# The last 512 tokens in two chunks of 256, the first load in halves, two chunks' values copied beside the rotation

## The edit

The last chunk of 4 tiles becomes two of 2. A chunk of 2 tiles puts two key blocks of 256 columns into one score tile of 512, so a full quad is made of 8 matmuls instead of 4. `LATE_LOCAL` follows the number of chunks, from 1 to 2. The first 512 tokens are loaded in two halves from two queues, and the loads of the weights are counted by three semaphores instead of one. The copies of the values out of PSUM are items of their own (`vals`); for the global values of chunk 0 and the local values of the last chunk they stand in chains beside the rotation, for all others between the projections as before. ScalarE may take steps of the last local chunk ahead of the exponentials at the end. The ranks and assumed times of the model have other values. The diff, cut:

```diff
 WIN = 32
 FF = 352
 
-SIZES = (4, 4, 4, 4)
+SIZES = (4, 4, 4, 2, 2)
 NC = len(SIZES)
 FIRST = [sum(SIZES[:c]) for c in range(NC)]
...
-JOB_BANK, JOB_SLACK = 6, 1.77
+JOB_BANK, JOB_SLACK = 6, 1.54
...
+VALUES_ASIDE = (("global", 0), ("local", NC - 1))
+PATIENCE = {"start": 0.27, "middle": 0.11, "tail": 0.29}
+RANK = {"weights": 0.56, "vals": 0.25, "turns": 0.2, "between": 1.09, "post": 1.78, "final": 1.99, "local": 2.83,
+        "local_last": 0.3, "keys_soon": 0.17, "keys": 3, "ffn_late": 2.24, "ffn": 1.69, "downs_held": 1.39,
+        "downs": 3, "qk": 0.41, "qk_early": 2.84, "pv": 3, "pv_single": 1.41, "pv_lag": 2.88}
+RANK_TAIL = {"vals": 2.22, "turns": 1.75, "between": 0.18, "post": 1.86, "final": 2.06, "local": 2.73,
+             "local_last": 0.1, "ffn_late": 2.63, "ffn": 2.63, "downs_held": 0.1, "downs": 0.93, "qk": 1.67,
+             "qk_early": 0.93, "pv": 1.69, "pv_single": 1.74, "pv_lag": 0.86}
+HELP_SLOW = 0
+SAME_MODE, SCORES_AHEAD, PV_HOLD = 2.58, 2.57, 0
 PE_LATE = 0.23
-HELP_LATE, HELP_BUSY = -0.22, 1.23
...
-FFN_FROM, FFN_TO = 76.59, 118.77
-BLOCK_PACE, KEYS_LEAD = 1.43, 97.94
-X_LOADED = (4.8, 5.6, 6.3, 7.0)
-WEIGHTS_LOADED, FFN_LOADED = 7.0, 9.0
+FFN_FROM, FFN_TO = 132.54, 106.33
+BLOCK_PACE, KEYS_LEAD = 2.01, 114.65
+X_LOADED, HALF_LOADED = (4.4, 5.6, 6.3, 7.0), 4.6
+LATENT_LOADED, WEIGHTS_LOADED, FFN_LOADED = 5.0, {"w_q": 5.9, "w_local": 7.2}, 9.0
 
...
 
 def prep(k, c):
-    items = [("norm", k, c), ("turn_x", k, c)] + [("proj", k, c, i) for i in range(n_proj(c))]
-    if k == "local":
-        items.append(("projv", c))
+    halves = range(n_proj(c))
+    items = [("norm", k, c), ("turn_x", k, c)]
+    if (k, c) in VALUES_ASIDE:
+        items += [("proj", k, c, i) for i in halves]
+    else:
+        items += [x for i in halves for x in (("proj", k, c, i), ("vals", k, c, i))]
+        if k == "local":
+            items.append(("projv", c))
     return items + [("rope", k, c)] + [
...
     keys = [x for c in range(NC) for x in prep("global", c) + [("xn", c)]]
-    keys[1:1] = [("w_turn",), ("w_q",), ("w_up",)]
+    weights = [("w_turn",), ("w_q",), ("w_up",)]
...
-    return {"key_roots": roots["global"], "value_roots": roots["local"], "turns": [], "between": between, "post": post, "local": local, "keys": keys, "ffn": ffn, "downs": downs, "final": final}
+    aside = {f"values_{k}": [("vals", k, c, i) for i in range(n_proj(c))] + [("projv", c)] * (k == "local")
+             for k, c in VALUES_ASIDE}
+    return {**aside, "weights": weights, "key_roots": roots["global"], "value_roots": roots["local"], "turns": [], "between": between, "post": post, "local": local, "keys": keys, "ffn": ffn, "downs": downs, "final": final}
 
...
-        return [(one(n * (QC + KC)), (), act(n * (QC + KC)))] + [(0.19, (), act(32) + 0.09)] * n
+        return [(one(n * (QC + KC)), (), act(n * (QC + KC)))]
+    if kind == "vals":
+        return [(0.19, (), act(32) + 0.09)] * min(2, SIZES[item[2]] - 2 * item[3])
...
-        waiting = self.next_block < RG * len(self.quads) and self.scores_left(t) < JOB_SLACK
+        waiting = self.rank is RANK and self.next_block < RG * len(self.quads) and self.scores_left(t) < JOB_SLACK
...
+                if q.kind == "global":
+                    ready = max([ready] + [self.seen("DVE", ("vals", "global", chunk_of(p.v), (p.v - FIRST[chunk_of(p.v)]) // 2))
+                                           for p in q.pieces[0]])
+                else:
+                    ready = max(ready, self.seen("DVE", ("projv", q.c)))
...
+        if self.rank is RANK_TAIL and self.help_step(t, 1e9, True):
+            return True
...
-            if item is None:
+            if item is None or last and not (name == "local" and item[2:3] == (NC - 1,)):
...
-            sp.dma_start(x_sb[:, chunk(0), :], x_v[:, chunk(0), :]).then_inc(x_loaded[0], 16)
-            sp.dma_start(kvd_raw[:], g_kv_down).then_inc(attn_w_loaded, 16)
-            sp.dma_start(kvup[:, 0:KC], g_k_up).then_inc(attn_w_loaded, 16)
-            sp.dma_start(kvup[:, KC:2 * KC], g_v_up).then_inc(attn_w_loaded, 16)
-            sp.dma_start(wq_raw["global"][:], g_wq).then_inc(attn_w_loaded, 16)
-            sp.dma_start(nw["global"][:], norm1_w.rearrange("(d a) -> d a", a=1)).then_inc(attn_w_loaded, 16)
+            sp.dma_start(x_sb[:, 0:SIZES[0] // 2, :], x_v[:, 0:SIZES[0] // 2, :]).then_inc(x_loaded[0], 16)
+            sp.dma_start(kvd_raw[:], g_kv_down).then_inc(latent_w_loaded, 16)
+            sp.dma_start(kvup[:, 0:KC], g_k_up).then_inc(latent_w_loaded, 16)
+            sp.dma_start(kvup[:, KC:2 * KC], g_v_up).then_inc(latent_w_loaded, 16)
+            sp.dma_start(wq_raw["global"][:], g_wq).then_inc(query_w_loaded, 16)
+            sp.dma_start(nw["global"][:], norm1_w.rearrange("(d a) -> d a", a=1)).then_inc(query_w_loaded, 16)
...
+            act.dma_start(x_sb[:, SIZES[0] // 2:SIZES[0], :], x_v[:, SIZES[0] // 2:SIZES[0], :]).then_inc(half_loaded, 16)
...
-            if kind == "proj" and op == 0 and item[2]:
+            if kind == "proj" and item[2]:
                 for signal, count in seen.item("rope", item[1], item[2] - 1):
                     engine.wait_ge(signal, count)
-            if kind == "proj" and op:
+            if kind == "vals":
                 for signal, count in seen.consts(2):
                     engine.wait_ge(signal, count)
                 for signal, count in seen.item("root", item[1], item[2]):
...
-                            for signal, count in seen.item("proj", "global", chunk_of(p.v), (p.v - FIRST[chunk_of(p.v)]) // 2):
+                            for signal, count in seen.item("vals", "global", chunk_of(p.v), (p.v - FIRST[chunk_of(p.v)]) // 2):
...
-                    pe.wait_ge(attn_w_loaded, 16 * 11)
+                    pe.wait_ge(latent_w_loaded, 16 * 3)
...
+                if c == 0 and op == n // 2:
+                    dve.wait_ge(half_loaded, 16)
...
-                    dve.wait_ge(attn_w_loaded, 16 * 11)
+                    dve.wait_ge(query_w_loaded, 16 * 2)
```

More of the change, by code:

```diff
@@ L55 @@
 MODE_SWITCH = {"qk": 0.107, "pv": 0.14, "full": 0.1}
[L56 to L64, removed]
+VALUES_ASIDE = (("global", 0), ("local", NC - 1))
[8 more added lines that the diff above has]
+SAME_MODE, SCORES_AHEAD, PV_HOLD = 2.58, 2.57, 0
 PE_LATE = 0.23
-HELP_LATE, HELP_BUSY = -0.22, 1.23
+HELP_LATE, HELP_BUSY = 0.16, 1.41
 IDLE, IDLE_END, IDLE_EACH = 0.7, 0.3, 0.22
@@ L400, in pe_ready @@
         if kind == "w_turn":
-            return WEIGHTS_LOADED
+            return LATENT_LOADED
         if kind == "w_up":
@@ L411, in pe_ready @@
             c = item[1]
-            t = max(self.seen("DVE", ("proj", "local", c, i)) for i in range(n_proj(c)))
+            t = max(self.seen("DVE", ("vals", "local", c, i)) for i in range(n_proj(c)))
             if c >= LOCAL_BUFS and self.quads_done <= self.last_quad.get(("local", c - LOCAL_BUFS, GROUP_PAIRS - 1), 1e9):
@@ L441, in step_ready @@
         if kind == "norm" and item[1] == "global":
-            t = X_LOADED[min(item[2], len(X_LOADED) - 1)]
+            t = HALF_LOADED if item[2] == 0 and op == SIZES[0] // 2 else X_LOADED[min(item[2], len(X_LOADED) - 1)]
         elif kind == "norm":
@@ L465, in step_ready @@
         elif kind in ("w_q", "w_local"):
-            t = WEIGHTS_LOADED
+            t = WEIGHTS_LOADED[kind]
         elif kind == "quant_w":
@@ L475, in step_ready @@
                 t = max(t, self.seen("DVE", ("rope", item[1], item[2] - 1)))
-            if op:
-                t = max(t, self.seen("DVE", ("root",) + item[1:3]))
+        elif kind == "vals":
+            t = max(self.seen("DVE", ("proj",) + item[1:]), self.seen("DVE", ("root",) + item[1:3]))
         elif kind == "root":
@@ L596, in pe_step @@
                 self.bank_user[b], self.bank_free[b] = item, 1e9
+                if item[0] == "proj":
+                    self.bank_user[b] = ("vals",) + item[1:]
             d = pe_parts(item)[part] + (MODE_SWITCH["full"] if self.last_mode != "full" else 0)
@@ L652, in pressing @@
             return self.pressing("keys", ("norm", "global", item[2]), engine) + 0.02
+        if name.startswith("values_"):
+            return self.rank["vals"]
+        if name == "weights":
+            return RANK["weights"]
         if name == "value_roots":
@@ L701, in activate, with help_step @@
         return True
-    def help_step(self, t, wanted):
+    def help_step(self, t, wanted, last=False):
         found, others = [], 0
@@ L723, in help_step @@
             self.reader[item] = "ACT"
+        if item[0] == "proj":
+            self.reader[("vals",) + item[1:]] = "ACT"
         return True
@@ L736, in step_made @@
         self.mark("DVE", end, "DVE", item)
-        if pe_parts(item):
+        if item[0] == "vals":
+            self.bank_free[self.bank[("proj",) + item[1:]]] = end
+        elif pe_parts(item) and item[0] != "proj":
             self.bank_free[self.bank[item]] = end
@@ L770, in dve_step @@
```

(29 more changed lines are left out.)

## What the kernel has to compute

```python
def rmsnorm(x, w):
    return x * jax.lax.rsqrt(jnp.mean(x * x, axis=-1, keepdims=True) + EPS) * w

def sdpa(q, k, v, mask):                      # 16 heads of 8, 4 key heads
    scores = jnp.einsum('bhqd,bhkd->bhqk', q, k) / np.sqrt(HD).astype(np.float32)
    scores = jnp.where(mask, scores, jnp.float32(-1e+30))
    return jnp.einsum('bhqk,bhkd->bhqd', jax.nn.softmax(scores, axis=-1), v)

def global_latent_attn(x, wq, w_kv_down, w_k_up, w_v_up, wo):
    q = split_heads(x @ wq, H)
    latent = x @ w_kv_down
    k = split_heads(latent @ w_k_up, KVH)
    v = split_heads(latent @ w_v_up, KVH)
    q, k = (rope(q, BASE_G), rope(k, BASE_G))
    q, k = (qk_norm(q), qk_norm(k))
    ...                                        # sdpa, causal mask
    return merge_heads(sdpa(q, k, v, causal)) @ wo

def local_gqa_attn(x, wq, wk, wv, wo):         # the same with wk, wv direct,
    mask = (diff >= 0) & (diff < WIN)          # and a window of 32 keys
    ...

def ffn(x, w_gate, w_up, w_down):              # 352 wide; fp4_linear rounds both
    h = _silu(fp4_linear(x, w_gate)) * fp4_linear(x, w_up)   # operands to fp4 in
    return fp4_linear(h, w_down)                             # blocks of 16

x = L0_attn_hidden
xn = _layernorm(x, axis=-1)
a = xn + global_latent_attn(rmsnorm(xn, norm1_w), ...)
a = a + local_gqa_attn(rmsnorm(a, norm2_w), ...)
out = x + a + ffn(xn, ...)
```

## Where the time went without the edit

| what | us |
|---|---|
| time, median of three runs | 341.44 (340.11 to 341.98) |
| time of the profiled execution | 341.06 |
| its span in the profile | 338.3 |
| TensorE busy, share of the span | 324.3, 96% |
| ScalarE busy | 296.6, 88% |
| VectorE busy | 271.2, 80% |
| the exponentials on ScalarE, 295 of 1055 ns | 271.0 |

### Its profile

How to read it: one execution, slowest core, us unless ns; L and a number is a source line. 1 busy time by engine, 2 the same in 40 slices (tenths; PEclk the granted TensorE clock), 3 DMA queues, 4 the chain that set the end, 5 groups by cost and what they waited for, 6 DMA issues and landing times.

```text
span 338.3 us, 10744 instructions
## 1 busy us (share of the span) xinstructions
PE 324.3 (96%) x4510; PEld 166.3 (49%) x4510; DVE 271.2 (80%) x735; ACT 296.6 (88%) x349; POOL 9.6 (3%) x34
## 2 busy tenths in 40 slices
PE   7999999999989999889999999999999999999995
PEld 2545454545534543445445545544445544478554
DVE  2998999999999986798976449725659977399994
ACT  1269989999999999999999999999999999984450
POOL 7300000000000000000000000000000000000000
PEclk9999999999999999999999999999999999999999
DMA  6200000000000000000000000000000000001021
GB/s 190 67 3 2 2 1 5 2 2 2 2 3 3 2 2 0 2 3 4 3 2 0 2 2 2 2 4 2 0 2 2 2 2 3 3 2 35 0 64 31
DMA packets 6676, 3.89 MB, mean 11 GB/s; under 512 B 1062, under 2 KB 6502, under 8 KB 6630
## 3 DMA queue, kind: packets, MB, share of 16 engines
q1 hardware_dynamic: 5766, 2.73, 2.9%
q10 hardware_dynamic: 864, 0.49, 0.5%
HBM read 2.17 MB, written 1.05 MB: 10 GB/s over the span
## 4 chain that ended last, share of the span: by engine, by line
PE 63%; DVE 25%; ACT 7%; issue 4%; POOL 0%; ACTq 0%; DVEq 0%; POOLq 0%
PE o_acc L1265 30%; PE scores L1225 9%; PE scores L1401 7%; ACT probs L1175 6%; PE scores L1291 5%; PE scores L1331 3%; DVE o_sb L1625 2%; PE scores L1420 2%; PE scores L1409 1%; PE scores L1361 1%; DVE QT_local L1688 1%; DVE qs L1467 1%; DVE q_tmp L1475 1%; PE scores L1375 1%; PE scores L1239 1%
## 5 line engine op out<-in xcount | busy, mean ns | idle before, releaser
L1175 ACT ACTIVATE probs<-scores 128x1024 f32<-128x1024 f32 (+1 forms) x295 | 271.0, 1055 | 4.8 <-PE scores L1230 2.5
L1265 PE MATMUL o_acc<-probs,Vg 128*32 128x256 f32 (+1 forms) x2304 | 144.0, 373 | 3.7 <-ACT probs L1175 2.3
L1265 PEld LDWEIGHTS o_acc<-probs,Vg 128*32 128x32 f32 x2304 | 60.9, 109 | 61.1 <-issue 22.2
L1225 PE MATMUL scores<-QT_global,KT_g 32*128 32x512 f16 (+3 forms) x640 | 53.7, 351 | 1.1 <-ACT probs L1175 0.5
L1225 PEld LDWEIGHTS scores<-QT_global,KT_g 32*128 32x128 f16 x640 | 14.3, 91 | 50.8 <-ACT probs L1175 40.0
L1291 PE MATMUL scores<-ident 128*128 128x512 f16 x128 | 32.4, 399 | 2.3 <-POOL ident L1069 1.9
L1760 DVE SCALAR_TENSOR_TENSOR h<-t_gate,scores 128x352 f32<-128x352 f32 x16 | 8.3, 517 | 27.6 <-ACT t_gate L1185 27.6
L1401 PE MATMUL scores<-wguT,xqT 128*128 128x352 f32 x64 | 26.8, 507 | 0.2
L1291 PEld LDWEIGHTS scores<-ident 128*128 128x128 f16 x128 | 12.3, 102 | 16.6 <-issue 3.9
L1765 DVE SCALAR_TENSOR_TENSOR h<-h,scores 128x352 f32<-128x352 f32 x16 | 8.3, 517 | 10.9 <-PE scores L1401 10.4
L1401 PEld LDWEIGHTS scores<-wguT,xqT 128*128 128x128 f32 x64 | 9.7, 188 | 7.3 <-issue 3.6
(11 more groups left out here) (195 smaller groups left out, 401.7 us busy)
## 6 DMA issues: line engine op xcount, KB each, us to landing
x_sb<-in_L_attn_hidden SPq DMA_DIRECT2D x4, 256.0 KB, 4.5
out<-x_sb SPq DMA_DIRECT2D x4, 256.0 KB, 2.3
rope_sb<-rope_tables ACTq DMA_DIRECT2D x1, 256.0 KB, 3.7
hq<-in_L_ffn_w_gate SPq DMA_DIRECT2D x1, 176.0 KB
hq<-in_L_ffn_w_up SPq DMA_DIRECT2D x1, 176.0 KB
wd_raw<-in_L_ffn_w_down SPq DMA_DIRECT2D x1, 176.0 KB, 4.8
l_wq_raw<-in_L_attn_l_wq ACTq DMA_DIRECT2D x1, 64.0 KB, 3.5
g_wq_raw<-in_L_attn_g_wq SPq DMA_DIRECT2D x1, 64.0 KB, 3.3
```

The source lines that it names most:

```text
L1175: nc.scalar.activation(probs[:, slot:slot + nb, 0:wide], scores[:, u["bank"]:u["bank"] + nb, 0:wide], ACT.Exp, scale=EXP_SCALE).then_inc(e ...
L1225: mm = nc.tensor.matmul(scores[:, banks[i], p.col:p.col + p.hi - p.lo], KT["global"][rows[i], p.g, 0, p.k0:p.k0 + P], qt[:, p.lo:p.hi], st ...
L1265: mm = nc.tensor.matmul(o_acc[RQ * i:RQ * (i + 1), lo:hi], v, probs[:, (RG * n + i) % RING, at:at + hi - lo], start=q.first and part == 0 ...
```

## Forecast, written ahead of the run

ScalarE's exponentials were taken to bound the kernel until 295.7 us, then VectorE a tail of 42.6 us. Sum: 341.4 − 2.3 (front) + 4.2 (stream) − 16 (tail) = 327.3 us; predicted 327 us, 318 to 337.

## On the chip

Run time went up by 0.56%.

The changed kernel takes 343.12 us (median of six runs, 342.71 to 343.71) beside 341.27 us for the kernel before: the ratio is 1.0056, 95% interval 1.0039 to 1.0072. The interval leaves out 1, so it is slower, by about 1.9 us. The span of its profile is 341.1 us (before 338.3).

A forecast was written before the change was run, and what follows sets the result against it.

The forecast's parts named there:

- The retuned ranks: Numbers that order the instructions: their new values were priced at nothing.
- Front: Before the exponentials: early weights give back 1.29 us, values aside 0.4, root's short steps some 0.6; −2.3 us.
- the preparation: The stretch ahead of the exponentials, put at 21 us.
- Stream: ScalarE's exponentials: local chunk 1's two quads, 2 × 2.11 us, move in, +4.2 us; extra weight loads should mostly hide.
- Tail: After the exponentials: some 7 us of the last local chunk's chain, about 4 of turned outputs, 5 of quantization leave; −16.
- the last quantization: In the tail on VectorE: its steps, 0.9 us and less, may leave it, whole 5 us.
- The strongest way to the other side: Doubled score matmuls serialize with weight loads, 0.33 us for each of 52 two-piece quads: +17, end 350 us; slower 0.06.

## Looking back

### Why the prediction was wrong

The kernel has a stream of exponentials on ScalarE, from the first one to the last product with global values, and behind it a tail. Scores are made in quads, each in four PSUM banks. The forecast was 327 us, faster with a chance of 0.89; measured were 343.12 us, 0.56% slower than before. The step that failed is "The retuned ranks I price at nothing".

**Main cause of the outcome.** The numbers that order the instructions were changed along with the chunks, and the new ones make ScalarE, which bounds the middle of the kernel, wait for scores and do more copies. On four chunks, with the new front in place, the new numbers cost 7.6 us (344.18 to 351.75 us) and raised ScalarE's idle in the stream from 7.5 to 16.4 us. The way is by the PSUM banks: in the order planned with the new numbers on four chunks 18 quads of scores must wait for the exponential just ahead of them, as other work holds banks that they need; in the changed kernel there are 14, in the kernel before 2. In the changed kernel's trace 4.2 of the 10.7 us of idle stand at such quads, and 1.2 us more than before where the second chunk's keys and queries are made; the rest is in small gaps that no run explains. The one number measured by itself is `JOB_SLACK`, 1.77 to 1.54 us, which lets other work take such banks: put alone into the kernel before it took 354.55 us instead of 340.69, with 15 such quads and ScalarE's idle in the stream at 13.6 us for 3.3. In the changed kernel it could not be undone alone, so its share there is not known. The split by itself, at the new numbers, is worth about 9.3 us (ratios to the kernel before of 1.0329 and 1.0056). The front with the values aside, at the old numbers on four chunks, cost 3.7 us. Together: +3.7 + 7.6 − 9.3 = +2.0, measured +1.9. This split of the cost goes by one path of single steps. By another it would look different: on five chunks the old numbers took 424.54 us, so there the new ones save some 81 us. They are what makes the split pay, and their price is paid in ScalarE's idle.

**Front, −2.3 forecast, −0.7 measured.** The latent weights did come early (copy at 6.12 us for 8.60). The rotation began at 12.20 for 13.02, because the feed-forward weights' quantization stood ahead of it in VectorE's order and waited 1.42 us for its load. The first exponential started at 23.36 for 24.07 (the 21 us that the forecast gives the preparation are too few; they enter no sum). That the same edits would reorder what comes behind them was not forecast: on four chunks with the old numbers they lengthened the stream by 6.4 us, 4.2 of them idle.

**Stream, +4.2 forecast for moved exponentials.** Exponentials in it grew by 6.3 us: the tail lost 3.5 (10.47 to 6.93), and all of them together became 2.7 us longer (270.97 to 273.71), in 312 instructions for 295 on the same columns. This term was mis-sized by 2.1 us. What was not in the sum at all is 7.5 us more of idle and 3.5 us more of copies and other work on ScalarE.

**Tail, −16 forecast, −13.7 measured.** The number came nearer than its reasons. Half of the last local chunk's rotation, two turned outputs of an earlier chunk and the last quantization did leave it, and VectorE's work there fell from 37.6 to 23.7 us. But the steps on half the tokens cost 0.6 of the whole ones (422 for 685 ns), not half, and the quantization, priced at 5 us, leaves the tail without the split too. On four chunks with the new front and the old numbers it was gone, VectorE had 6.4 us less to do there, and the tail was only 2.0 us shorter, so VectorE's work is not all that bounds it. On four chunks the new front and numbers had already shortened the tail from 42.7 to 36.7 us; the split brought the other 7.7. For the split alone, tail and stream together, the forecast had −11.8 us and the runs show −9.3.

**The strongest way to the other side** was that eight score matmuls for four serialize with their weight loads, +17 us. They don't: a two-piece quad takes 0.33 us as a quad of four does, and all score matmuls together are 54.3 us busy for 53.7 before. So that rival's direction came, and by another mechanism: luck.

A first explanation of the result, that TensorE's amount of work bounds the stream, fell as well: 12.6 us of work less on TensorE brought the changed kernel 1.9 us, and the same change brought the kernel before, which hardly idles, 2.9 us.

What stays open: how the 3.7 us of the front and the values aside divide, and what each of the new numbers costs inside the five-chunk order.

### What to carry to other kernels

Where the order of all engines is planned from a handful of numbers, a diff of those numbers is a change of the kernel and needs a price: one of them moved the kernel before by 13.9 us, while the split was worth 9.3. Here the planning model (`Plan`, with its assumed durations) had that price before any run: its ends for six kernels lie within 1.7 us of the measured spans, and it has the changed kernel 3.9 us behind the one before (the spans differ by 2.8). Before moving work from a slack tail into a stream that runs at 98.8% of its engine, ask what keeps that engine fed: here seven banks, of which a quad takes four, so that two held by other work put the next quad behind the exponential. Price half-size steps from their own durations (0.6 of a whole one here), not by halving.

### What the runs showed of the hardware

Eight score matmuls of 256 columns take the same 0.33 us as four of 512, though they load weights twice as often (864 loads for 640 in all, 15.6 us busy for 14.3). An exponential over two banks takes 1050 to 1073 ns and one over a single bank 620 to 682 ns. Successive ones overlap (two over two banks in 1.94 us); by busy time two on a single bank are about 0.2 us dearer than one on two (in the kernel before 8.2 us for 14 and 265.1 us for 281). A transposition of 128 x 256 takes 422 to 446 ns on VectorE where one of 128 x 512 takes 685 to 711.
